# Softmax sums of the context loop in PSUM columns, and the two halves of the turned x2 with exchanged banks and another order

### What does this kernel compute?

```python
x = x + xattn(ctx, layernorm(x))   # a = softmax(ctx @ q.T, axis=-1) over the 128 queries
                                   # x += a.T @ ctx
x = x + attn(layernorm(x))         # 16 heads, causal, w_attn, w_proj
h = layernorm(x)
x = x + h @ W.T + b + (h @ V_r) @ C.T
```

### What does the change do?

The sums of the loop's exponentials, which ScalarE wrote to an SBUF tile and VectorE read from there, are kept in four columns each of PSUM banks 2 and 3, in turns. The halves of the turned x2 exchange their banks: the first half is now in bank 1, the second in bank 3. In the projection, the matmul that is issued ahead of the second wait for `y_t_ready` is that of the first half instead of the second, and the second half's two matmuls now follow the first half's end.

```diff
@@ tiles and banks
-        sums = sb("sums", [P, 2, STEP])
...
+        sums = [bank[2][:, 2 * P:2 * P + STEP], bank[3][:, 2 * P:2 * P + STEP]]
...
-        x2_ps, x2_t_ps, ffn_ps = bank[6][:, 0:D], [bank[3][:, P:2 * P], bank[1][:, P:2 * P]], bank[0]
+        x2_ps, x2_t_ps, ffn_ps = bank[6][:, 0:D], [bank[1][:, P:2 * P], bank[3][:, P:2 * P]], bank[0]
@@ TensorE
             pe.wait_ge(y_t_ready, 1)
             project(0)
-            project_turned(1, 0)
+            project_turned(0, 0)
 
             pe.wait_ge(y_t_ready, 2)
             project(1).then_inc(x2_ready, 1)
-            project_turned(0, 0)
             project_turned(0, 1).then_inc(x2_t_ready, 1)
+            project_turned(1, 0)
             project_turned(1, 1).then_inc(x2_t_ready, 1)
@@ ScalarE, in exponents(s)
-                                          bias=neg_max[:, b, t:t + 1], accum_out=sums[:, b, t:t + 1])
+                                          bias=neg_max[:, b, t:t + 1], accum_out=sums[b][:, t:t + 1])
@@ VectorE, in invert(s)
-                dve.reciprocal(inv_sums[:, b, 0:n], sums[:, b, 0:n]).then_inc(inverted, 1)
+                dve.reciprocal(inv_sums[:, b, 0:n], sums[b][:, 0:n]).then_inc(inverted, 1)
```

### What did one profiled run look like?

One profiled execution on the slowest core, in us unless ns is written; L12 is line 12 of the kernel. 1 busy time (PEld: TensorE's weight loads), 2 busy tenths in 40 slices (PEclk: granted clock), 3 DMA queues, 4 the chain that ended last, 5 costly groups with the idle time before them and its releaser, 6 DMA issues.

```text
span 103.0 us, 2268 instructions
## 1 busy us (share of the span) xinstructions
PE 97.8 (95%) x744; PEld 86.6 (84%) x744; DVE 75.8 (74%) x216; ACT 72.9 (71%) x269; POOL 65.4 (63%) x48
## 2 busy tenths in 40 slices
PE   5899999999999999999999999999999999997990
PEld 1489999799999999999999999999998884975660
DVE  0413859949999999997777977778879746599641
ACT  4019599499999999997779777798779604589510
POOL 6405499859999999999766976668868003305020
PEclk9999999999999999999999999999999999999999
DMA  4899999999999999999999999995000000000001
GB/s 80 307 415 417 407 413 407 404 410 410 406 406 409 404 409 410 412 407 409 407 407 410 407 406 406 396 370 198 2 0 0 0 6 0 0 0 0 6 0 51
DMA packets 8747, 27.86 MB, mean 270 GB/s; under 512 B 1121, under 2 KB 1825, under 8 KB 8737
## 3 DMA queue, kind: packets, MB, share of 16 engines
q1 hardware_dynamic: 8736, 27.73, 68.8%
HBM read 27.59 MB, written 0.13 MB: 269 GB/s over the span
## 4 chain that ended last, share of the span: by engine, by line
PE 74%; DMA 13%; SPq 5%; ACT 3%; DVE 1%; issue 1%
PE bank L334 32%; PE bank L346 19%; DMA cols_ring<-ctx_cols_dram 13%; PE bank L349 10%; SPq L229 3%; ACT head_exp L618 3%; SPq L237 2%; PE bank L355 1%; PE bank L476 1%; PE bank L420 1%; PE bank L537 1%; PE bank L466 1%; PE bank L521 1%; PE bank L401 1%; PE bank L426 1%; PE bank L370 1%
## 5 line engine op out<-in xcount | busy, mean ns | idle before, releaser
L290 POOL TENSOR_TENSOR rows_split<-rows_ring,rows_split 128x1024 fp32r<-128x1024 f32 (+1 forms) x25 | 58.4, 2334 | 17.1 <-ACT rows_split L555 17.0
L334 PE MATMUL bank<-query_t,cols_ring 128*128 128x128 f32 x392 | 47.5, 276 | 0.1
L334 PEld LDWEIGHTS bank<-query_t,cols_ring 128*128 128x128 f32 x392 | 45.7, 192 | 1.5 <-DMA cols_ring<-ctx_cols_dram 0.4
L566 ACT ACTIVATE bank<-bank,neg_max 128x128 f32<-128x128 f32 x98 | 33.0, 337 | 7.4 <-DVE neg_max L699 7.2
L346 PE MATMUL bank<-rows_split,probs 128*128 128x512 f32 x92 | 34.7, 413 | 0.0
L555 ACT CAST rows_split<-rows_ring 128x1024 fp32r<-128x1024 f32 (+1 forms) x25 | 25.8, 1033 | 6.4 <-DMA rows_ring<-ctx_rows_dram 5.2
L716 DVE SCALAR_TENSOR_TENSOR probs<-bank,inv_sums,probs 128x128 fp32r<-128x128 f32 x98 | 27.6, 344 | 0.9
L349 PE MATMUL bank<-rows_split,probs 128*128 128x256 f32 x92 | 25.7, 279 | 0.0
L699 DVE TENSOR_REDUCE neg_max<-bank 128x4 f32<-128x512 f32 (+1 forms) x25 | 16.8, 671 | 8.5 <-PE bank L334 8.4
L346 PEld LDWEIGHTS bank<-rows_split,probs 128*128 128x128 f32 x92 | 17.4, 189 | 3.0
L566 ACT ACTIVATION_READ_ACCUMULATOR bank<-bank,neg_max 128x1 f32 x98 | 19.8, 202 | 0.0
(11 more groups left out here) (102 smaller groups left out, 65.7 us busy)
## 6 DMA issues: line engine op xcount, KB each, us to landing
cols_ring<-ctx_cols_dram SPq DMA_DIRECT2D x24, 512.0 KB, 14.8
rows_ring<-ctx_rows_dram SPq DMA_DIRECT2D x24, 512.0 KB, 15.1
wqk_sb<-w_qk_dram SPq DMA_DIRECT2D x1, 512.0 KB, 11.5
cols_ring<-ctx_cols_dram SPq DMA_DIRECT2D x1, 256.0 KB, 11.4
rows_ring<-ctx_rows_dram SPq DMA_DIRECT2D x1, 256.0 KB, 12.2
wv_sb<-w_v_dram SPq DMA_DIRECT2D x1, 256.0 KB, 11.6
wproj_sb<-w_proj_dram SPq DMA_DIRECT2D x1, 256.0 KB, 10.3
wffn_sb<-w_ffn_dram SPq DMA_DIRECT2D x1, 256.0 KB, 9.5
```

What stands on the lines that cost most here:

```text
L290: pool.tensor_tensor(rows_split[:, b, 0:n, 1, :], rows_ring[:, slot * STEP:slot * STEP + n, :], rows_split[:, b, 0:n, 0, :].bitcast(F32), ...
L334: last = pe.matmul(into[:, t * P:(t + 1) * P], cols_ring[:, slot * STEP + t, c, :], query_t[:, c, :], start=(c == 0), stop=(c == DC - 1))
L566: last = act.activation(on[:, t * P:(t + 1) * P], on[:, t * P:(t + 1) * P], ACT.Exp, bias=neg_max[:, b, t:t + 1], accum_out=sums[:, b, t:t ...
```

### What were the times without the change?

| | before |
|---|---|
| median of three runs | 104.71 us |
| the profiled execution's own time | 104.79 us |
| its span | 103.0 us |
| TensorE matmul busy | 97.8 us (95%) |
| VectorE busy | 75.8 us (74%) |
| ScalarE busy | 72.9 us (71%) |
| GpSimd busy | 65.4 us (63%) |
| chain that ended last: TensorE | 74% of the span |
| chain that ended last: DMA | 13% |
| mean granted TensorE clock | 0.999 |
| last use of GpSimd (rstd of the third layer norm) | 99.22 to 99.78 us |

### What happened to the run time?

The edit hardly moved the run time (-0.4%).

The median fell from 104.84 us to 104.45 us (22 runs each); the ratio is 0.996 with a 95% interval of 0.9944 to 0.9977, a gain of 0.24 to 0.59 us. The profiled execution of the kernel after took 105.02 us, more than its median: its first loads landed late (TensorE waits 0.4 us for them), and its loop runs half a microsecond later than that of before. So the two traces are compared stage by stage, not by absolute times.

What follows compares the result with a forecast made beforehand. TensorE was taken to set the loop's pace, and the path through the first copy of the turned x2 the end. Sums in PSUM 0, new order 0.2 us less: 104.71 - 0.2 = 104.5 us, range 104.0 to 104.9 us.

Steps and rivals of the forecast that it cites:

- The end: After the loop: one projection fewer before the first copy of the turned x2 starts it 0.22 us earlier; most survives.
- ScalarE's slack: In the loop: ScalarE and VectorE have about 0.4 us of slack per step, so moving the sums changes the time by 0.
- Its rival: Loop's accumulator reads into PSUM cost 0.17 us more each, 7 us over 25 steps: about 111.5 us; chance 0.04 (slower by over 1%).
- I count 0 for this part: In the loop: moving the sums of the exponentials from SBUF to two idle PSUM banks changes the time by 0.
- The reciprocal from PSUM: VectorE's reciprocal in each loop step, reading the sums from PSUM: perhaps 0.06 us change, inside the slack.

### Why was the prediction right in its time, and where its account was wrong?

The prediction was 104.5 us, and 104.45 us was measured. That it came so close is partly luck: the forecast was a gain of 0.2 us on 104.71 us, the median of three runs. Over 22 runs the kernel before had 104.84 us, and the gain was 0.39 us (interval 0.24 to 0.59 us), which leaves the forecast gain just outside. The main cause that the traces show is the new order of the projections at the end: it brings 0.22 us. A second one, which the prediction did not have, brings 0.11 us in the loop.

- **The end: right.** The prediction said that the first copy of the turned x2 would start one projection earlier, 0.22 us (six of these matmul instructions took 0.83 us, two took 0.39 us, and a projection is two of them), and that nearly all of it would reach the end. The stretch from the first straight projection to the final VectorE operation went from 3.33 to 3.11 us. With the new order and banks alone it was 3.11 us as well. With the last matmul of the first half put two projections later than in the change, it was 3.55 us, 0.44 us more, in the same banks; so the order counts, and not the exchange of the banks alone. The second copy came in time: it was done at 99.85 us, and the last matmuls, from 99.45 us on, took 1.15 us against 1.13 us before.
- **ScalarE's slack: right.** The prediction counted nothing for cheaper sums, since ScalarE and VectorE wait for TensorE in every step. Its rival, reads that cost 0.17 us more each, had the wrong sign. The accumulator read fell from 202 to 165 ns, the wait for the maximum grew from 6.5 to 8.4 us in the window from 30 to 75 us. With 0.31 us of useless copies added to every step of the kernel before, the ratio to before was 0.9999 [0.9977, 1.0021]. By the Trainium skill (ScalarE: Activation LUTs, section on what each stage is for) PSUM is the lower-latency destination of an ACTIVATE; the read of the accumulator agrees, 165 against 202 ns.
- **"I count 0 for this part": the step that failed.** The prediction looked at where the sums are written and not at the tile that disappears. Without its 32 bytes per partition the tiles behind it move in SBUF, the probabilities and the split rows, which TensorE reads, among them. TensorE's step fell from 3.180 to 3.174 us, about 0.11 us over 17 steps. That the addresses do it, and not PSUM, is shown by two kernels: with the sums still in SBUF, but behind all other tiles, the step was 3.173 us; with the sums in PSUM and an unused tile of the same size in their old place, it was 3.180 us.
- **The reciprocal from PSUM: mis-sized, without effect.** It was put at 0.06 us more and took 5 ns more (172 to 177 ns).

Of the measured 0.39 us between the medians the traces explain 0.33 us; the interval of the gain, 0.24 to 0.59 us, holds both. How the times split between the two causes stays open. The runs of all kernels but that with the late half, those of before among them, were fitted together (199 runs, one offset for each group that shared its runs of before): the order 0.12 +- 0.11 us, the low addresses 0.21 +- 0.10 us, the sums in PSUM 0.08 +- 0.10 us. The bounds are for 95%. The traces' 0.22, 0.11 and 0 us each lie within them, but the first two close to the edge, and other splits fit better; the runs by themselves don't show that the order is the larger cause.

The start times of the matmuls, in ns and in the mean of 15 steps, show where in a step the 6.7 ns are lost. From the first weighing matmul to the next step's first score matmul it took 1476 to 1477 ns in the five kernels with the old places and 1472 to 1473 ns in the five without. The first two score matmuls behind them took 220 to 222 against 218 ns, and the other score matmuls kept 112 ns each. So the loss lies at the matmuls that read the moved tiles, and right behind them. Which of the moved tiles counts stays open.

### What carries over to other kernels?

Where two results are copied on one engine and then used in turn, issue the matmuls of the first result together, and let the second's run under the first copy: every projection ahead of the first copy cost its full 0.22 us here. A loop bound by TensorE, like this one, doesn't repay cheaper work on the engines that wait for it; but when a change adds or drops an SBUF tile, repeat it with a pad of the same size before the gain is put down to what the change was about.

### What did the runs show that was not expected?

- The place of the SBUF tiles changed TensorE's step: all five kernels without the 32 bytes had 3.173 to 3.174 us, and all five with them 3.180 us, whichever memory the sums were in (in one of the five, that with the useless copies, the tiles lay another 6400 bytes higher). It is 0.2% of the step. Since 6400 is a multiple of 64, only two places modulo 64 bytes were tried; what other shifts do is not shown.
- With the sums in PSUM the accumulator read got shorter, and what stands beside it got longer: the exponential rose from 338 to 357 ns and the cast of the rows from 1051 to 1081 ns (30 to 75 us). The other kernels with the sums in PSUM had 356 ns and 1074 to 1081 ns, those with the sums in SBUF 338 to 340 ns and 1052 to 1060 ns. The exponentials of one step nevertheless followed each other every 306 ns instead of every 346 ns, so that the longer records overlap more.
- The start of the kernel scatters more than this change is worth: in the profiled executions of before and after the same step of the loop began at 22.98 and 23.51 us.
